# Fourth unit's values between two halves of the next unit's transposes: a change of order in a five-engine pipeline

## The chip, the cores and the metric

The kernel runs on one core of a Trainium2 chip. Times are device microseconds of that core, from the launch's first to its last instruction. One core has five engines with instruction queues of their own, which are executed in order: TensorE (PE in the profile, with weight loads as PEld), VectorE (DVE), ScalarE (ACT), GpSimd (POOL) and SyncE (SP, which issues transfers here). They wait for each other through semaphores.

## The reference

128 sequences of 32 rows of 256 numbers go through two layers; a context of 257 rows belongs to each sequence. Everything is float32 but the ternary feed-forward part.

```python
x = x + cross_attention_0(layernorm(x), ctx)      # one head, 257 keys
x = x + causal_self_attention_0(layernorm(x))     # 32 keys
x = x + ffn_0(layernorm(x))                       # quantised, 256 -> 1024 -> 256, gelu
x = x + cross_attention_1(layernorm(x), ctx)      # 16 heads of 16, 257 keys
x = x + local_attention_1(layernorm(x))           # a window of 5
x = x + experts_1(layernorm(x))                   # 8 experts, top 2, capacity
```

The change lies in `cross_attention_1`: for each head, `attn = softmax(q @ k.T / 4)` and `ctx = attn @ v`.

## The kernel before

**Tiles and slots.** A tile is 128 rows, that is 4 sequences; there are 32. All layers but the experts run in one loop of slots that is written out in full: in slot s each engine does steps of several tiles at once, each tile at another depth of the network (`at(s + 3, c0_scores)` is the first layer's cross attention of tile s + 3, `at(s - 1, s1_q)` the last self attention of tile s - 1). The five engines have a list of steps each, in functions named `slot(s)`, and these lists, written by hand, are the order of the work. The experts follow the loop, in blocks of 128 tokens. `at(t, step, *unit)` calls the step if tile t exists.

**Units.** The second layer's cross attention of a tile is done in four units, one per sequence. Of a unit TensorE makes the scores (`unit_scores`, L1252, into four banks of PSUM), VectorE the row maxima in two halves (`unit_max`, L1788), ScalarE the exponentials of four groups of heads (`unit_probs`, L1426), TensorE transposes them in two halves of two groups (`unit_probs_T`, L1260), ScalarE copies each half out of PSUM (L1430), and TensorE multiplies with the values (`unit_values`, L1271: 64 matmuls of 128x32 by 17 columns in the profile, into one bank per unit). VectorE adds the last key (`unit_own`, L815) and inverts the sums (`unit_inverse`, L821), GpSimd scales (`unit_scaled`, L933) and VectorE turns the result (`unit_turned`, L825). The scores of a unit go into the banks of the unit before, so they wait for its copied transposes.

**Around the change.** In slot s, TensorE has the scores of unit 0 of tile s + 1, then values 2 and 3 of tile s, the products and scores of the last self attention (`s1_v_scores`, L714 and L765), the transposes of the first cross attention (`c0_norm_T`, L1100), the two halves of unit 0's transposes with the first self attention's transposes between them (`s0_norm_T`, L1167), then `c0_q` and the scores of unit 1. `s0_norm_T` writes the bank of value 3 and so waits until `unit_own` has read it. VectorE has in the same place the maxima of unit 0, `unit_own` and `unit_inverse` of units 2 and 3, the absolute maximum of the feed-forward's hidden row (`ff_hidden_scale`, L1740 to L1745), `unit_turned` of unit 2, the masking of the last self attention (`s1_masked`, L800, L802), and the quantising of the hidden row (`ff_quantise_hidden`, L1750, L1752). ScalarE has the gelu of the hidden row, a table load, the exponentials and the copies.

**GpSimd's queue** holds behind the scaling of units 2 and 3 the routing entries of a tile for the experts (`scatter_behind`, two indirect DMAs at L1566, in later slots only), the last key's values, three bias additions and the inverse deviations (L909), of which `router_rstd` is read by VectorE's `ro_norm` (L797). SyncE loads the contexts of a later tile when `unit_own` has ended the unit that used the buffer.

Of the kernel before, what the change touches and what calls it, by code (L numbers as in the profile page):

```python
# [490 lines left out]
def stack_phase(nc, first, t_in, const, logits, ps, constants, consts_loaded, zero, contexts, w2, w2_in, table, table_in, tab_i, places, places_in, rt,  # L491
# [206 lines left out]
    def at(t, step, *unit):  # L698

        name = step.__name__  # L700
        left = CLOSING.get(name, int(name in ("unit_own", "unit_inverse", "unit_scaled", "unit_turned") and unit[0] >= 2))
        if 0 <= t < tiles - left:
            step(t, *unit)
# [256 lines left out]
    with nc.Block() as block:  # L960
# [88 lines left out]
        def _(pe):  # L1049
# [235 lines left out]
            def slot(s):  # L1285
# [28 lines left out]
                at(s + 2, ff_up1)  # L1314
                at(s + 1, unit_scores, 0)
                at(s, unit_values, 2)
                at(s, unit_values, 3)
                at(s - 1, s1_v_scores)
                at(s + 4, c0_norm_T)
                at(s + 1, unit_probs_T, 0, 0)  # L1320
                at(s + 3, s0_norm_T)
                at(s + 1, unit_probs_T, 0, 1)
                at(s + 4, c0_q)
                at(s + 1, unit_scores, 1)
                at(s + 3, s0_qkv)
# [4 lines left out]
            for s in SLOTS:  # L1330
                slot(s)
# [282 lines left out]
        def _(dve):  # L1614
# [205 lines left out]
            def slot(s):  # L1820
# [27 lines left out]
                at(s + 1, unit_max, 0, 0)  # L1848
                at(s + 1, unit_max, 0, 1)
                at(s, unit_own, 2)  # L1850
                at(s, unit_own, 3)
                at(s, unit_inverse, 2)
                at(s, unit_inverse, 3)
                at(s + 2, ff_hidden_scale)
                at(s, unit_turned, 2)
                at(s - 1, s1_masked)
                if s == tiles - 2:
# [25 lines left out]
            for s in SLOTS:  # L1883
                slot(s)
# [522 lines left out]
```

## Time and profile before

| | |
|---|---|
| median of 3 runs | 1426.5 us (1425.46 to 1429.1) |
| the profiled execution | 1423.56 us |
| its span in the profile | 1421.7 us |
| TensorE matmuls busy | 1344.6 us, 95% |
| VectorE, ScalarE, GpSimd busy | 863.1, 780.4, 647.8 us |
| mean granted TensorE clock | 0.985 of full speed |

The profile is of one execution. Busy time is the union of an engine's instructions; the ends of matmuls are modelled, so that a row of matmuls can overlap the next by a tenth or so. In a timeline a row is a run of equal instructions: start, length, engine, line, and in brackets the idle time before it with what ended it; "issue" is idle time for which the profile shows no cause. The tile loop ends shortly after 850 us, the experts' phase takes the rest.

### The profile page before, as it was taken

To read this page: it belongs to the slowest core of one execution; us is meant where nothing else is said; L and a number is where in the kernel's file an instruction comes from. 1 tells how busy PE (TensorE), PEld (TensorE's weight loads), DVE (VectorE), ACT (ScalarE), POOL (GpSimd) and SP (SyncE) were. 2 spreads that over 40 slices of the span, in tenths; PEclk is the share of its full clock that TensorE was granted. 3 is DMA by queue.
4 is the path that set the end of the run, shared out by engine and by line. 5 is a ranking of instruction groups with operands and counts; after the bars stand their busy time and mean duration, and the time that the engine had idled before them with its cause. 6 is when DMAs were issued, how large, how long until landed. Compare 5 with 4: busy or idle time off the path is not lost. (4 is left out here: it accounts for less than half of the span.)

```text
span 1421.7 us, 51433 instructions
## 1 busy us (share of the span) xinstructions
PE 1344.6 (95%) x19870; PEld 1133.9 (80%) x19903; DVE 863.1 (61%) x3111; ACT 780.4 (55%) x1855; POOL 647.8 (46%) x1195
## 2 busy tenths in 40 slices
PE   8789999999999988999999978999999999999996
PEld 6467777777777767777777756899999999999995
DVE  5679999999988878899999965333111111111110
ACT  1588888888877777888888865321111111111111
POOL 1234444443454545554555543466544434443442
PEclk9899999999999999999999988999999999999999
DMA  9424444343433333343333314666666666666662
GB/s 328 162 75 117 124 114 125 106 125 105 120 117 93 115 111 98 103 134 105 115 108 106 112 69 149 220 182 186 174 178 178 188 182 180 184 184 184 181 181 56
DMA packets 91179, 201.77 MB, mean 142 GB/s; under 512 B 13568, under 2 KB 48128, under 8 KB 79840
## 3 DMA queue, kind: packets, MB, share of 16 engines
q1 hardware_dynamic: 72304, 176.97, 38.4%
q0 software_dynamic: 15680, 18.69, 7.4%
q10 hardware_dynamic: 2992, 3.28, 0.7%
q8 instruction: 142, 2.33, 0.7%
q14 instruction: 61, 0.50, 0.1%
HBM read 180.88 MB, written 18.29 MB: 140 GB/s over the span
## 5 line engine op out<-in xcount | busy, mean ns | idle before, releaser
L2165 ACT ACTIVATE heT<-ps 128x512 f32<-128x512 f32 x142 | 84.7, 597 | 412.0 <-PE ps L2091 383.5
L2091 PEld LDWEIGHTS ps<-xeT,w_block 128*128 128x128 f32 x2272 | 264.6, 192 | 3.7 <-issue 0.2
L2091 PE MATMUL ps<-xeT,w_block 128*128 128x128 f32 x2272 | 266.1, 275 | 0.0
L2078 PE MATMUL ps<-contexts,heT 128*128 x1136 | 257.5, 379 | 1.6 <-DVE ye L1972 1.6
L1426 ACT ACTIVATE x_prob<-ps,x_nmax 128x257 f32<-128x257 f32 x512 | 210.7, 473 | 67.3 <-DVE x_nmax L1788 64.3
L2078 PEld LDWEIGHTS ps<-contexts,heT 128*128 128x128 f32 x1136 | 210.1, 190 | 27.5 <-issue 2.0
L1788 DVE TENSOR_REDUCE x_nmax<-ps 128x2 f32<-128x514 f32 x256 | 169.2, 682 | 15.8 <-PE ps L1252 14.1
L1260 PE MATMUL ps<-constants,x_prob 128*128 128x128 f32 x1024 | 153.1, 281 | 8.4 <-ACT x_prob L1426 7.2
L1430 ACT ACTIVATE x_probT<-ps 128x512 f32<-128x512 f32 x256 | 147.0, 622 | 10.6 <-PE ps L1260 6.3
L1971 DVE COPY to_ix<-places 128x1 uint32 x71 | 10.9, 154 | 231.5 <-PE ps L2078 223.0
L2206 POOL TENSOR_TENSOR rt_hold<-constants 128x1 f32<-128x1 f32 x143 | 34.4, 240 | 225.3 <-DVE ye L1972 124.2
L1260 PEld LDWEIGHTS ps<-constants,x_prob 128*128 128x128 f32 x1024 | 120.1, 144 | 21.0 <-ACT x_prob L1426 14.4
L933 POOL TENSOR_TENSOR x_scaled<-x_own,x_rinv 128x64 f32<-128x64 f32 x128 | 36.3, 294 | 207.4 <-DVE x_rinv L821 207.0
L2212 POOL DMA_INDIRECT out<-ye,to_ix x71 | 113.0, 1591 | 28.5 <-issue 24.0
L1271 PEld LDWEIGHTS ps<-contexts,x_probT 128*32 128x32 f32 x8192 | 90.2, 110 | 39.7 <-ACT ffn_hidden L1396 15.2
L1271 PE MATMUL ps<-contexts,x_probT 128*32 128x17 f32 x8192 | 93.1, 186 | 12.3 <-issue 10.8
L1252 PE MATMUL ps<-contexts,query_blocks 32*64 32x257 f32 x2048 | 89.0, 403 | 11.3 <-ACT x_probT L1430 8.9
L1990 DVE COPY xeT<-ps 128x256 f32<-128x256 f32 x71 | 30.1, 424 | 85.5 <-PE ps L2069 85.4
L2209 POOL DMA_INDIRECT xe<-xnorm,from_ix x69 | 69.0, 1000 | 22.4 <-issue 20.3
L1550 POOL TENSOR_TENSOR x_lastv<-contexts,x_prob 128x68 f32<-128x68 f32 x128 | 44.1, 344 | 60.7 <-ACT x_prob L1426 60.3
L1252 PEld LDWEIGHTS ps<-contexts,query_blocks 32*64 32x64 f32 x2048 | 30.2, 130 | 44.4 <-ACT x_probT L1430 28.1
L907 POOL TENSOR_TENSOR self_var_eps<-self_moments,epsilon 128x1 f32<-128x1 f32 x64 | 12.1, 189 | 88.9 <-DVE self_moments L793 88.9
(280 smaller groups left out, 2714.4 us busy)
## 6 DMA issues: line engine op xcount, KB each, us to landing
w_block<-in_m_w SPq DMA_DIRECT2D x71, 1024.0 KB
contexts<-in_cn SPq DMA_DIRECT2D x112, 272.0 KB
contexts<-in_cT SPq DMA_DIRECT2D x112, 257.0 KB
contexts<-in_m_w SPq DMA_DIRECT2D x8, 1024.0 KB
contexts<-in_cn SPq DMA_DIRECT2D x4, 1088.0 KB
contexts<-in_lastk SPq DMA_DIRECT2D x32, 136.0 KB
contexts<-in_cT SPq DMA_DIRECT2D x4, 1028.0 KB
xin<-in_x SPq DMA_DIRECT2D x32, 128.0 KB, 2.1
```

Of the source, the lines that this page charges most:

```text
L1252: i = mm(ps[h * HS:(h + 1) * HS, r, 0:KEYS], qblk[t % 2][r * GD:(r + 1) * GD, h, u, :, :].rearrange("p e q -> p (e q)"), cT[t % RING][r * ...
L1260: i = tr(ps[:, r, n * P:(n + 1) * P], p1[u % 2][:, r, n * P:(n + 1) * P], ident[:])
L1271: i = mm(b[rows_of, r * DH1:(r + 1) * DH1], p1T[u % 2][:, r, n, rows_of], cn_heads[t % RING][:, u, n, column, :], start=n == 0, stop=n == ...
L1426: A(p1[u % 2][:, r, :], ps[:, r, 0:KEYS], ACT.Exp, bias=nmax1[u % 2][:, r:r + 1]).then_inc(e1_ok.handle, 1)
L1430: A(p1T[u % 2][:, 2 * j:2 * j + 2].rearrange("p r k t -> p r (k t)"), ps[:, 2 * j:2 * j + 2, 0:KT * P], ACT.Copy).then_inc(t1_ok.handle, 1)
L1550: tt(lastv[u % 2][:].rearrange("p (r d) -> p r d", r=RG), lastk[t % RING][:, u, :].rearrange("p (r d) -> p r d", r=RG), p1[u % 2][:, :, KE ...
L1788: v_.tensor_reduce(nmax1[u % 2][:, 2 * j:2 * j + 2], ps[:, 2 * j:2 * j + 2, 0:KEYS], AX, ALU.max, negate=True).then_inc(m1_ok.handle, 1)
L2078: t = mm(ps[:, 3, 0:D], heT[b][:, k, :], w2[:, e, k, :], start=k == 0, stop=k == FK - 1)
L2091: t = mm(ps[:, half, at:at + P], w1[b][:, k, f * P:(f + 1) * P], xeT[b][:, k, :], start=k == 0, stop=k == H - 1)
L2165: A(heT[b][:, half * FK // 2:(half + 1) * FK // 2, :].rearrange("p k t -> p (k t)"), ps[:, half, :], ACT.Gelu).then_inc(heT_ok.handle, 1)
L2209: g.indirect_dma_start(xe[b][:], None, sources[round_of(u, n)], bass.IndirectOffsetOnAxis(ap=from_ix[b][:], axis=0)).then_inc(xe_in[b], 16)
L2212: g.indirect_dma_start(sums[round_of(u, n)], bass.IndirectOffsetOnAxis(ap=to_ix[b][:], axis=0), ye[b][:], None, compute_op=ALU.add).then_i ...
```

## The change

On TensorE, `unit_values` of unit 3 is moved from behind unit 2's to the place between the two halves of the next unit's transposes, and `s0_norm_T`, which stood in that place, behind the second half. On VectorE, `ff_hidden_scale` is moved ahead of `unit_own` of unit 3, and with that ahead of both inverses.

```diff
@@ slot(s) of TensorE
                 at(s + 1, unit_scores, 0)
                 at(s, unit_values, 2)
-                at(s, unit_values, 3)
                 at(s - 1, s1_v_scores)
                 at(s + 4, c0_norm_T)
                 at(s + 1, unit_probs_T, 0, 0)
+                at(s, unit_values, 3)
+                at(s + 1, unit_probs_T, 0, 1)
                 at(s + 3, s0_norm_T)
-                at(s + 1, unit_probs_T, 0, 1)
                 at(s + 4, c0_q)
@@ slot(s) of VectorE
                 at(s, unit_own, 2)
+                at(s + 2, ff_hidden_scale)
                 at(s, unit_own, 3)
                 at(s, unit_inverse, 2)
                 at(s, unit_inverse, 3)
-                at(s + 2, ff_hidden_scale)
                 at(s, unit_turned, 2)
```

TensorE's queue in the middle of the loop, before. L1252 are the scores of unit 0, L1271 the values of units 2 and 3, L1260 the halves of the transposes, L1167 is `s0_norm_T`:

```order
L1252 MATMUL ps<-contexts,query_blocks 64x257 x8
L1271 MATMUL ps<-contexts,x_probT 32x17 x64
L714 MATMUL ps<-w_a_Wv,self_normT 128x256 x2
L765 MATMUL ps<-self_normT,self_qT 32x32 x8
L1100 MATMUL ps<-constants,cross_norm 128x128 x2
L1260 MATMUL ps<-constants,x_prob 128x128 x4
L1167 MATMUL ps<-constants,self_norm 128x128 x2
L1260 MATMUL ps<-constants,x_prob 128x128 x4
L714 MATMUL ps<-cross_normT,x_A 128x128 x4
```

And the same place in TensorE's queue now:

```order
L1252 MATMUL ps<-contexts,query_blocks 64x257 x8
L1271 MATMUL ps<-contexts,x_probT 32x17 x32
L714 MATMUL ps<-w_a_Wv,self_normT 128x256 x2
L765 MATMUL ps<-self_normT,self_qT 32x32 x8
L1100 MATMUL ps<-constants,cross_norm 128x128 x2
L1260 MATMUL ps<-constants,x_prob 128x128 x4
L1271 MATMUL ps<-contexts,x_probT 32x17 x32
L1260 MATMUL ps<-constants,x_prob 128x128 x4
L1167 MATMUL ps<-constants,self_norm 128x128 x2
L714 MATMUL ps<-cross_normT,x_A 128x128 x4
```

The 64 matmuls of two units (one of these is two in the profile) have become two runs of 32 with other work between them, and L1167 has gone behind the second half.

VectorE's queue in one slot, as a difference; L815 is `unit_own`, L821 `unit_inverse`, L1740 to L1745 are `ff_hidden_scale`:

```order
-L815 TENSOR_TENSOR x_own<-ps,x_lastv 128x68 x2
-L821 RECIPROCAL x_rinv<-x_own 128x4 x2
-L1740 TENSOR_REDUCE ffn_absmax<-ffn_hidden 128x1
-L1742 TENSOR_SCALAR ffn_absmax<-ffn_absmax 128x1
-L1744 RECIPROCAL ffn_qscale<-ffn_absmax 128x1
-L1745 TENSOR_SCALAR ffn_dequant<-ffn_absmax,fw_scale 128x1
+L815 TENSOR_TENSOR x_own<-ps,x_lastv 128x68
+L1740 TENSOR_REDUCE ffn_absmax<-ffn_hidden 128x1
+L1742 TENSOR_SCALAR ffn_absmax<-ffn_absmax 128x1
+L1744 RECIPROCAL ffn_qscale<-ffn_absmax 128x1
+L1745 TENSOR_SCALAR ffn_dequant<-ffn_absmax,fw_scale 128x1
+L815 TENSOR_TENSOR x_own<-ps,x_lastv 128x68
+L821 RECIPROCAL x_rinv<-x_own 128x4 x2
```

The four operations of the hidden row now stand ahead of the fourth unit's `unit_own`, and both inverses behind it.

## Rows read from the trace of the kernel before

**Rows 1.** The page: busy time of the engines, and a DMA queue (packets, MB, share).

```profile
PE 1344.6 (95%) x19870; PEld 1133.9 (80%) x19903; DVE 863.1 (61%) x3111; ACT 780.4 (55%) x1855; POOL 647.8 (46%) x1195
...
q8 instruction: 142, 2.33, 0.7%
```

**Rows 2.** Timeline of TensorE at L1201 in four slots: start, length, instructions.

```profile
237.10 0.28 PE L1201 MATMUL ps<-identb,ffn_xq 128*128 128x128 bf16 x2
...
336.47 0.28 PE L1201 MATMUL ps<-identb,ffn_xq 128*128 128x128 bf16 x2
...
604.62 0.28 PE L1201 MATMUL ps<-identb,ffn_xq 128*128 128x128 bf16 x2
...
803.72 0.28 PE L1201 MATMUL ps<-identb,ffn_xq 128*128 128x128 bf16 x2
```

**Rows 3.** Timeline of TensorE and VectorE in a slot with a gap.

```profile
550.85 0.28 PE L1201 MATMUL ps<-identb,ffn_xq 128*128 128x128 bf16 x2
...
553.60 1.18 PE L1271 MATMUL ps<-contexts,x_probT 128*32 128x17 f32 x108
556.73 0.37 PE L1271 MATMUL ps<-contexts,x_probT 128*32 128x17 f32 x20 [1.95 <-issue]
...
578.29 0.28 PE L1201 MATMUL ps<-identb,ffn_xq 128*128 128x128 bf16 x2
...
560.74 0.87 DVE L1750 TENSOR_SCALAR ffn_hidden<-ffn_hidden,ffn_qscale 128x1024 f32<-128x1024 f32 x1
```

**Rows 4.** DMA view of 554 to 557 us: queue, packets, MB.

```profile
q8 instruction: 1, 0.02, 2.8%
```

**Rows 5.** Timeline of TensorE in a slot without a gap.

```profile
239.85 1.33 PE L1271 MATMUL ps<-contexts,x_probT 128*32 128x17 f32 x128
241.11 1.13 PE L714 MATMUL ps<-w_a_Wv,self_normT 128*128 128x256 f32 x4
...
242.71 0.63 PE L1260 MATMUL ps<-constants,x_prob 128*128 128x128 f32 x4
243.17 0.38 PE L1167 MATMUL ps<-constants,self_norm 128*128 128x128 f32 x2
243.41 0.66 PE L1260 MATMUL ps<-constants,x_prob 128*128 128x128 f32 x4
...
249.22 0.33 PE L1260 MATMUL ps<-constants,x_prob 128*128 128x128 f32 x1 [0.21 <-ACT x_prob L1426]
```

**Rows 6.** Timeline of ScalarE in the same slot: exponentials of units 0 and 1.

```profile
241.80 1.55 ACT L1426 ACTIVATE x_prob<-ps,x_nmax 128x257 f32<-128x257 f32 x4
...
248.32 0.84 ACT L1426 ACTIVATE x_prob<-ps,x_nmax 128x257 f32<-128x257 f32 x2 [0.62 <-DVE x_nmax L1788]
```

**Rows 7.** Timeline of VectorE in the same slot.

```profile
241.33 0.35 DVE L815 TENSOR_TENSOR x_own<-ps,x_lastv 128x68 f32<-128x68 f32 x2
241.60 0.29 DVE L821 RECIPROCAL x_rinv<-x_own 128x4 f32<-128x4 f32 x2
...
243.31 0.19 DVE L1745 TENSOR_SCALAR ffn_dequant<-ffn_absmax,fw_scale 128x1 f32<-128x1 f32 x1
...
243.93 0.19 DVE L800 SCALAR_TENSOR_TENSOR self_masked<-ps,constants 128x32 f32<-128x32 f32 x1 [0.28 <-ACT self_val L890]
...
244.26 0.78 DVE L1750 TENSOR_SCALAR ffn_hidden<-ffn_hidden,ffn_qscale 128x1024 f32<-128x1024 f32 x1
```

**Rows 8.** GpSimd: timeline of the same slot, L1566's line, timeline of a later slot.

```profile
241.90 0.54 POOL L933 TENSOR_TENSOR x_scaled<-x_own,x_rinv 128x64 f32<-128x64 f32 x2 [1.84 <-DVE x_rinv L821]
...
L1566 POOL DMA_INDIRECT table<-rt_entries,rt_place x40: 955/1040/1302, 393.2 to 852.3; - x40
...
689.68 0.57 POOL L909 TENSOR_TENSOR router_rstd<-router_var_eps,minus_half 128x1 f32<-128x1 f32 x1
```

**Rows 9.** Timeline of VectorE in that later slot.

```profile
690.35 0.76 DVE L797 TENSOR_SCALAR x_norm<-x,router_moments,router_rstd 128x256 f32<-128x256 f32 x1
...
693.62 0.69 DVE L1788 TENSOR_REDUCE x_nmax<-ps 128x2 f32<-128x514 f32 x1
```

## The prediction, made before the changed kernel was run

> **What bounds the kernel now.** I read the page first. TensorE is busy 95% of the span [rows 1], so a gain must remove a pause of TensorE, and one new wait in its queue is enough for a loss. Next I read TensorE's timeline at an instruction that each slot of the tile loop holds once (L1201). Four slots between 237.10 and 336.47 take 99.4 us, 24.8 each; eight between 604.62 and 803.72 take 199.1, 24.9 each; but the ten from 336.47 to 604.62 take 268.2, 26.8 each [rows 2]. At 24.8 those ten would take 248: **20 us are lost there**. The timeline of such a slot shows where. Values 2 and 3 (L1271, 128 matmuls in a run) stop after the 108th, and the rest follows at 556.73, behind 1.95 us put down to "issue", that is to nothing the profile shows [rows 3]. Then the DMA view of 554 to 557 us: it holds one packet of the instruction queue [rows 4]; the page counts 142 of them with 2.33 MB, 16.4 KB each [rows 1]. So TensorE most likely ran out of instructions: 128 matmuls pass in 1.33 us [rows 5], with one weight load to a matmul (19,903 to 19,870 in the page [rows 1]), the densest run that I saw.
>
> In a slot without such a gap other engines bind the order around the change. TensorE starts value 2 at 239.85, the self-attention's products at 241.11 and the first half of the transposes at 242.71 [rows 5]. ScalarE's exponentials start at 241.80; two take 0.84 and four 1.55, so the second ends at 242.64 and the fourth at 243.35 [rows 6]. The first half starts 0.07 behind the second, and the second half, at 243.41, 0.06 behind the fourth: **both halves stand on ScalarE's heels**, and value 3 fills TensorE's time before the first. VectorE is nearly full too: between own value 2 at 241.33 and masking at 243.93 it idles 0.28 [rows 7]. ScalarE waits 0.62 for its next maxima before 248.32, and TensorE 0.21 for ScalarE before 249.22 [rows 5, 6]. VectorE, ScalarE and TensorE are one chain here, almost without slack.
>
> **The change part by part.** No instruction is added or removed.
>
> *The gaps.* In [rows 3] the matmuls behind the gap ran 3.13 behind value 2's start (553.60 to 556.73). Before them stand 108 pairs, 216 instructions. In the new order the first 216 are value 2 (128), products (20 pairs, 40), cross transposes (4), the half of the transposes (8) and 18 pairs of value 3. That place comes about 3.5 behind value 2's start (next paragraph), later than 3.13, so the instructions are there. I take all gaps as gone, with what followed them: **-20 us**. Bounds: 0, if they have another cause, and -20.
>
> *TensorE.* A value takes half of 241.11 - 239.85, 0.63. The products and the cross transposes took 1.60 (241.11 to 242.71); now they follow value 2 at 240.48 and end at 242.08. The first half still waits for its exponentials until 242.71: 0.63 of new idle time. It takes 0.46 (to 243.17), and **value 3 runs from 243.17 to 243.80**, where it used to end at 241.1. The second half, s0_norm_T and c0_q follow, and the next scores start 0.6 later than before. The 0.21 at 249.22 and VectorE's lateness cover that, so it is not the term that counts.
>
> *VectorE.* Own value 3 ran at 241.50 (two in 0.35), and both inverses were done at 241.89 [rows 7]. Now own value 3 stands behind ff_hidden_scale, whose four operations took 241.8 to 243.50; they move up and end about 243.2. It then waits for value 3: 243.80, 0.07 for the last result (1.33 against 1.26) and 0.1 of hand-over, 243.97. The first inverse is ready 0.27 later and GpSimd's scaling starts at about 244.35, takes 0.27 (0.54 for two [rows 8]), VectorE turns the result (L825) from 244.65, and masking starts about 244.82 in place of 243.93: **+0.9**. Quantising, the maxima of unit 1, the exponentials at 248.32 and the transposes at 249.22 follow without slack and move by 0.9, and the slot with them. Does a late VectorE lengthen a slot one for one? The slot of [rows 3] says so: L1750 starts 9.89 behind its L1201, 2.73 more than the 7.16 of the clean slot (244.26 [rows 7], less its L1201 at 237.10 [rows 2]), and the slot takes 27.44, 2.6 over 24.8. Lower bound 0.6, TensorE's own delay; upper bound 1.1, if the hand-overs take twice as long.
>
> *GpSimd.* The scaling of units 2 and 3 moves from 241.90 to 244.35, 2.4 us, and all that is queued behind it as well. In slots without table entries there is room. But L1566 is issued 40 times from 393.2 us on, with a median of 1.04 [rows 8], two to a slot: 17 slots up to 830. They stand between the scaling and the router's inverse deviation, which then starts at 689.68 and ends at 690.25 [rows 8], with VectorE's router normalisation at 690.35 on its heels and the maxima of unit 2 at 693.62 [rows 9]. Now the deviation ends at 692.7, the normalisation starts 2.35 later, and the maxima, 3.27 behind it in a full queue, too. What ScalarE and TensorE have to give behind them is a few tenths. I take **2.2** for such a slot (bounds 0.9, if this queue has hidden slack, and 2.5).
>
> The sum: 12 slots from 90 to 387 us by 0.9 = 10.8; 17 slots by 2.2 = 37.4; gaps -20. **+28**. The last slots of the loop, in which the engines are half empty, and the experts' phase, whose order stays, count nothing. The profiled execution took 1423.6 (span 1421.7) and would take 1452; the median of the runs, 1426.5, is 2.9 above it: **1454.5**.
>
> SyncE's loads of a tile's fourth batch wait for own value 3, so they go out 2.5 us later; their buffers are for a tile several slots on: no cost. s0_norm_T writes value 3's bank and waits for own value 3 (read by 244.15); it stands there at 244.26, just covered. Were it not, c0_q behind it would slip by tenths.
>
> **A rule that speaks against the first term.** The gap lies in a run of 256 instructions and beside a 16 KB packet of the instruction queue [rows 3 to 5]. The Trainium skill, "Runtime: NRT & Kernel Launch", section "Instruction fetch mechanics", says that the sequencer fetches a block of 16 KiB, 256 instructions, while it executes the one before, and that crossing a border between blocks is mostly hidden. The packet's size agrees; hiding does not fit 1.95 us. By that rule the gaps have another cause and may stay: the sum would be the +48 of the delays.
>
> **The rivals.** *A: the gaps decide* (faster). Own value 3's lateness is absorbed, since GpSimd waited 1.84 before its scaling [rows 8] and could catch up, and only TensorE's idle time counts: 0.6 less the 0.21 of 249.22 and what else it waits, say 0.3 in 29 slots, +9, with -20 for the gaps: **1415**. It decides if VectorE's masking comes no more than 0.3 later. For it: the gaps are the largest loss in view, and thinning the dense run is what would end them. Against: VectorE's 0.28 of idle time. *B: no GpSimd delay.* 0.9 in all 29 slots is 26, less 20: +6, **1433**. For it: GpSimd is busy 46% [rows 1]. Against: 0.10 us between the deviation and its reader. *C: the gaps stay,* as by the rule above: +48, **1475**. *D: the change does not do what it says:* value 3 runs later and nobody waits for it, while the gaps turn up elsewhere; **1426**.
>
> **How the numbers follow.** The forecast (1442 to 1466) 0.52; A 0.15; B 0.15; C 0.10; D 0.08. Faster or slower is meant by over 0.3%, 4.3 us, about what a measurement of this kernel tells from no change: faster 0.15, within it 0.08, slower 0.77. The range is 1422 to 1472: it leaves out A and most of C, and takes in the bounds (12 by 0.6 and 17 by 0.9, less 20, is +2.5; 12 by 1.1 and 17 by 2.5, with a third of the gaps left, is +42).
>
> **What would show it.** In the profile after: no "issue" gap over 0.5 us at L1271 or L765 between 336 and 605; TensorE waiting 0.6 for ScalarE before the first half; on VectorE two new waits, for value 3 at L815 (0.7) and for GpSimd at L825 (0.3 or more); in slots with L1566, VectorE waiting over 1 us for the router's deviation; slots of 25.6, and of 27 with entries. The forecast is wrong if L1750 starts no later behind L1201 than 7.2, if slots with entries are no longer than others, or if the gaps stay.

## The result, and the profile after

The changed kernel takes 1467.65 us (median of 4 runs, 1462.09 to 1469.84), the kernel before on the same chip 1425.98 (4 runs, 1423.0 to 1429.1): a ratio of 1.0287, 95% interval 1.026 to 1.0314. It is **slower by 41.7 us**. The forecast was 1454.5 in a range of 1422 to 1472: the side and the range hold, and 13 us are missing in the sum. The profiled execution took 1467.5 us with a span of 1465.7, 44.0 more than before.

The page after: engines, the instruction queue, then groups with busy time, mean ns, and idle time before them:

```profile
PE 1368.3 (93%) x19902; PEld 1135.3 (77%) x19903; DVE 879.8 (60%) x3111; ACT 783.3 (53%) x1855; POOL 641.3 (44%) x1195
...
q8 instruction: 142, 2.33, 0.7%
...
L1426 ACT ACTIVATE x_prob<-ps,x_nmax 128x257 f32<-128x257 f32 x512 | 211.1, 474 | 111.8 <-DVE x_nmax L1788 108.3
...
L1260 PE MATMUL ps<-constants,x_prob 128*128 128x128 f32 x1024 | 156.6, 282 | 30.6 <-ACT x_prob L1426 30.4
...
L1271 PE MATMUL ps<-contexts,x_probT 128*32 128x17 f32 x8192 | 96.7, 187 | 1.7 <-ACT ffn_hidden L1396 0.3
```

Two waits have grown and one has gone. ScalarE's idle time before its exponentials, nearly all of it for VectorE's maxima, is 111.8 us (67.3 before), and TensorE's before the transposes, nearly all for the exponentials, is 30.6 (8.4 before). TensorE's idle time at the values, 12.3 us before with 10.8 of it "issue", is down to 1.7. The instruction queue moved the same 142 packets as in [rows 1]: what was fetched did not change, only what TensorE did meanwhile.

Timeline of TensorE at L1201, which answers to [rows 2]:

```profile
169.76 0.28 PE L1201 MATMUL ps<-identb,ffn_xq 128*128 128x128 bf16 x2
...
274.64 0.28 PE L1201 MATMUL ps<-identb,ffn_xq 128*128 128x128 bf16 x2
...
597.51 0.28 PE L1201 MATMUL ps<-identb,ffn_xq 128*128 128x128 bf16 x2
...
624.10 0.28 PE L1201 MATMUL ps<-identb,ffn_xq 128*128 128x128 bf16 x2
...
652.98 0.28 PE L1201 MATMUL ps<-identb,ffn_xq 128*128 128x128 bf16 x2
```

The first two rows are four slots apart: 26.22 each, where the same slots took 24.70 before. A usual slot with table entries takes 26.59 (597.51 to 624.10); the next one takes 28.88. From one L1201 to the next, the 44.0 us divide like this: the start and the first two slots +2.5; the 12 slots up to the first table entries 296.95 before and 312.85 now, **+15.9**; the 17 slots with entries 443.4 before and 467.9 now, **+24.5**; everything behind them +1.1. The +2.5 at the start is not shown to be the change's: the first two slots had a mean granted clock of 0.81 and 0.88 here and 0.86 and 1.00 before, and in the first experiment, which leaves the loop alone, they took as long as here (19.9 and 25.3 us).

A slot without entries on TensorE (this answers to [rows 5]):

```profile
251.18 0.74 PE L1271 MATMUL ps<-contexts,x_probT 128*32 128x17 f32 x64
251.85 1.13 PE L714 MATMUL ps<-w_a_Wv,self_normT 128*128 128x256 f32 x4
...
254.00 0.66 PE L1260 MATMUL ps<-constants,x_prob 128*128 128x128 f32 x4 [0.40 <-ACT x_prob L1426]
254.59 0.74 PE L1271 MATMUL ps<-contexts,x_probT 128*32 128x17 f32 x64
255.26 0.66 PE L1260 MATMUL ps<-constants,x_prob 128*128 128x128 f32 x4
...
259.81 1.16 PE L714 MATMUL ps<-x_W,x_outT 128*128 128x128 f32 x8 [0.60 <-DVE x_outT L825]
...
262.05 0.66 PE L1260 MATMUL ps<-constants,x_prob 128*128 128x128 f32 x4 [0.21 <-ACT x_prob L1426]
```

The values have become two runs of 64, the first half of the transposes now waits 0.40 for ScalarE, and a wait of 0.60 for VectorE's L825 is new. The same slot on VectorE and GpSimd, for [rows 7, 8]:

```profile
255.38 0.23 DVE L815 TENSOR_TENSOR x_own<-ps,x_lastv 128x68 f32<-128x68 f32 x1 [0.88 <-PE ps L1271]
...
256.16 0.25 DVE L825 STREAM_TRANSPOSE x_outT<-x_scaled 128x64 f32<-128x64 f32 x1 [0.34 <-POOL x_scaled L933]
256.33 0.15 DVE L800 SCALAR_TENSOR_TENSOR self_masked<-ps,constants 128x32 f32<-128x32 f32 x1
...
256.62 1.25 DVE L1750 TENSOR_SCALAR ffn_hidden<-ffn_hidden,ffn_qscale 128x1024 f32<-128x1024 f32 x1
257.90 1.10 DVE L1752 TENSOR_SCALAR ffn_hq<-ffn_hidden 128x1024 bf16<-128x1024 f32 x1
258.92 0.68 DVE L1788 TENSOR_REDUCE x_nmax<-ps 128x2 f32<-128x514 f32 x1
...
255.83 0.55 POOL L933 TENSOR_TENSOR x_scaled<-x_own,x_rinv 128x64 f32<-128x64 f32 x2 [4.44 <-DVE x_rinv L821]
...
256.59 0.73 POOL L913 TENSOR_TENSOR x_bias<-x,r_x_bo 128x256 f32<-128x256 f32 x1
257.28 1.17 POOL L913 TENSOR_TENSOR self_x_bias<-x,r_a_bv 128x256 f32<-128x256 f32 x1
```

And from the kernel before, in the slot of [rows 7], the maxima and the two additions:

```profile
246.09 0.68 DVE L1788 TENSOR_REDUCE x_nmax<-ps 128x2 f32<-128x514 f32 x1
...
243.76 0.73 POOL L913 TENSOR_TENSOR x_bias<-x,r_x_bo 128x256 f32<-128x256 f32 x1
244.44 1.18 POOL L913 TENSOR_TENSOR self_x_bias<-x,r_a_bv 128x256 f32<-128x256 f32 x1
```

Take each start less its slot's L1201 (248.43 here, 237.10 before). Masking (L800) stands at 7.90 where it stood at 6.83: 1.07 later. The maxima behind the quantising stand at 10.49 where they stood at 8.99: 1.50 later, and 1.52 is what the slot is longer. **Between the two, VectorE lost another 0.43 us that no wait in its rows explains: L1750 took 1.25 in place of 0.78** [rows 7]. It runs beside two GpSimd additions (L913), which are now queued behind the late scaling. Before, the first of them began 0.50 ahead of L1750 and was nearly over (243.76 to 244.49, against 244.26); now both start together. This holds for ten of the 12 slots without entries. In all 17 slots with entries the entries push the additions further back: L1750 takes 0.74 or 0.75 there, and the additions meet L854 and L275 in place of it. In the slot from 624.10 these two took 0.86 and 0.71, against 0.58 and 0.18 in the one from 604.62 before.

### The profile page after: what moved, and what is told of

Same layout as the page of the kernel before. It is cut to its first block and busy times, and to the rows that moved or that the text cites. A ratio compares the mean times of both kernels' runs of the same rounds, so it can differ in the third digit from the quotient of the medians.

```text
span 1465.7 us, 51465 instructions
## 1 busy us (share of the span) xinstructions
PE 1368.3 (93%) x19902; PEld 1135.3 (77%) x19903; DVE 879.8 (60%) x3111; ACT 783.3 (53%) x1855; POOL 641.3 (44%) x1195
## 5 line engine op out<-in xcount | busy, mean ns | idle before, releaser
L1426 ACT ACTIVATE x_prob<-ps,x_nmax 128x257 f32<-128x257 f32 x512 | 211.1, 474 | 111.8 <-DVE x_nmax L1788 108.3
L1260 PE MATMUL ps<-constants,x_prob 128*128 128x128 f32 x1024 | 156.6, 282 | 30.6 <-ACT x_prob L1426 30.4
L1260 PEld LDWEIGHTS ps<-constants,x_prob 128*128 128x128 f32 x1024 | 118.3, 144 | 50.2 <-ACT x_prob L1426 45.5
L1271 PEld LDWEIGHTS ps<-contexts,x_probT 128*32 128x32 f32 x8192 | 91.7, 111 | 34.8 <-ACT ffn_hidden L1396 15.3
L1271 PE MATMUL ps<-contexts,x_probT 128*32 128x17 f32 x8192 | 96.7, 187 | 1.7 <-ACT ffn_hidden L1396 0.3
L1252 PE MATMUL ps<-contexts,query_blocks 32*64 32x257 f32 x2048 | 90.8, 411 | 6.8 <-ACT x_probT L1430 5.0
L1252 PEld LDWEIGHTS ps<-contexts,query_blocks 32*64 32x64 f32 x2048 | 30.5, 132 | 39.3 <-ACT x_probT L1430 20.7
L907 POOL TENSOR_TENSOR self_var_eps<-self_moments,epsilon 128x1 f32<-128x1 f32 x64 | 12.3, 192 | 91.4 <-DVE self_moments L793 91.4
```

Source lines behind the costliest of these rows:

```text
L1252: i = mm(ps[h * HS:(h + 1) * HS, r, 0:KEYS], qblk[t % 2][r * GD:(r + 1) * GD, h, u, :, :].rearrange("p e q -> p (e q)"), cT[t % RING][r * ...
L1260: i = tr(ps[:, r, n * P:(n + 1) * P], p1[u % 2][:, r, n * P:(n + 1) * P], ident[:])
L1271: i = mm(b[rows_of, r * DH1:(r + 1) * DH1], p1T[u % 2][:, r, n, rows_of], cn_heads[t % RING][:, u, n, column, :], start=n == 0, stop=n == ...
L1426: A(p1[u % 2][:, r, :], ps[:, r, 0:KEYS], ACT.Exp, bias=nmax1[u % 2][:, r:r + 1]).then_inc(e1_ok.handle, 1)
```

## Experiments

Each section is one question. The kernel before ran beside each on the same chip: a median of 1428.64 (13 runs) beside the experiments of the first three sections, 1425.4 (13) beside the two with the fourth addition moved, and 1426.69 (18) beside the others. The ratios are to these runs; they were worked out from the single runs, and differ from the quotient of the two medians by up to 0.15%.

### Are the gaps made by where the program's instructions lie?

Nothing of the loop is touched. 32 more warming matmuls stand ahead of it, which moves every later instruction of TensorE to another place in the fetched program:

```diff
-            keep_busy(13)
+            keep_busy(45)
```

> The kernel before with 32 more idle-time matmuls ahead of the tile loop, which move every instruction behind them by 128 places in TensorE's stream (two matmuls and two weight loads each); the order in the loop stays. Theory 1 (the gaps are a late block of instructions, and the border between blocks drifts slowly through the dense run of values 2 and 3): the slots with gaps are other ones. The border lies 128 places earlier in the stream's pattern, so the gaps leave the slots between 336 and 605 us and come back, if at all, at the very start and towards the end of the loop, in some 4 to 6 slots instead of 10; the tile loop gets 8 to 12 us shorter, and the whole some 5 us shorter, since the added matmuls may cost a few us at the start. Theory 2 (the gaps come from what the slots in the middle do, loads or table entries): the same ten slots of 25 to 28.5 us, and the time of before or slower by the added matmuls, up to +7 us.

Measured: 1425.59 us (10 runs), ratio 0.9992 (0.9969 to 1.0015). The start is 12.3 us longer, but the 30 slots up to the last take 744.1 us where they took 755.1. From 204 to 675 us there is no gap over 0.12 at L1271 and the slots take 24.5 to 25.1. Other gaps have come: one of 1.39 at L1271 in the slot from 178.8, and up to 1.16, at several lines, in each of the six slots from 675 us to the loop's last. Rows of TensorE's timeline in this run (a slot that held a gap in its old place, then two of the new ones):

```profile
551.88 0.28 PE L1201 MATMUL ps<-identb,ffn_xq 128*128 128x128 bf16 x2
576.65 0.28 PE L1201 MATMUL ps<-identb,ffn_xq 128*128 128x128 bf16 x2
...
732.24 0.25 PE L765 MATMUL ps<-self_normT,self_qT 128*32 128x32 f32 x3 [0.82 <-issue]
758.42 0.32 PE L765 MATMUL ps<-self_normT,self_qT 128*32 128x32 f32 x12 [1.16 <-issue]
```

The loop got 11 us shorter, as expected, but the whole did not change: the added matmuls cost 12.3 us and not the few that I had allowed.

The same list of steps, the same data and waits, and the gaps lie elsewhere. So they come from the place of the instructions in the fetched program, not from the steps. That is what the first term of the sum rests on. The traces show it more directly, too. All runs together hold 46 "issue" gaps of over 0.6 us in the loop. Every one of them ends 1.17 to 1.50 us behind the landing of a packet of the instruction queue, though such packets come some 6 us apart; for the gap of [rows 3], the packet moved from 554.11 to 555.46 and the matmuls went on at 556.73. And three of the runs below (the kernel before with three operations moved, and the first two with value 3 ahead of both halves) have the most complete records of TensorE. If one counts its matmuls and weight loads from the start of the program, all 15 such gaps of these runs lie at a multiple of 256 plus 193 or 194, under two different orders of its steps.

### What does each half of the change do alone?

VectorE's half on the kernel before (TensorE keeps its old order):

```diff
                 at(s, unit_own, 2)
+                at(s + 2, ff_hidden_scale)
                 at(s, unit_own, 3)
                 at(s, unit_inverse, 2)
                 at(s, unit_inverse, 3)
-                at(s + 2, ff_hidden_scale)
```

> The kernel before with the VectorE half of the change alone: the hidden row's scale ahead of own value 3, TensorE's order as before. Theory 1 (what costs time is how late own value 3, and with it GpSimd's scaling, is): own value 3 moves by 1.7 us, scaling starts 1.7 later, masking about 0.3 to 0.5 later, so slots without gaps take 25.1 to 25.3 in place of 24.7, slots with table entries 25.5 to 26, and the gaps of before stay in their ten slots; +8 to +18 us over before. Theory 2 (only TensorE's new idle time costs): VectorE's order costs nothing, within 3 us of before.

Measured: 1441.05 us (4 runs), ratio 1.01 (1.006 to 1.0139). Slots without entries take 25.23, 0.53 more than before. Rows of VectorE and GpSimd in one of them (its L1201 is at 241.37):

```profile
248.29 0.15 DVE L800 SCALAR_TENSOR_TENSOR self_masked<-ps,constants 128x32 f32<-128x32 f32 x1
...
248.57 1.26 DVE L1750 TENSOR_SCALAR ffn_hidden<-ffn_hidden,ffn_qscale 128x1024 f32<-128x1024 f32 x1
249.87 1.10 DVE L1752 TENSOR_SCALAR ffn_hq<-ffn_hidden 128x1024 bf16<-128x1024 f32 x1
...
247.79 0.54 POOL L933 TENSOR_TENSOR x_scaled<-x_own,x_rinv 128x64 f32<-128x64 f32 x2 [3.46 <-DVE x_rinv L821]
...
248.55 0.73 POOL L913 TENSOR_TENSOR x_bias<-x,r_x_bo 128x256 f32<-128x256 f32 x1
249.24 1.18 POOL L913 TENSOR_TENSOR self_x_bias<-x,r_a_bv 128x256 f32<-128x256 f32 x1
```

L1750 starts 7.20 behind L1201, where it stood at 7.16 before. I had expected masking 0.3 to 0.5 later; it is 0.09 later (6.92 against 6.83), and L1750 0.04. What is new is the length of L1750, 1.26, since the additions now start where it starts. A slot's 0.53 is this stretch and no more. The old gaps are there, up to 1.95 us. Slots with entries and without a gap take 25.6 to 26.7, where they took 24.5 to 25.2, and in two of them VectorE waits 0.77 for the router's deviation: this half alone is enough to bring the delay of GpSimd's queue.

TensorE's half alone, that is the changed kernel with VectorE's old list:

```diff
                 at(s, unit_own, 2)
-                at(s + 2, ff_hidden_scale)
                 at(s, unit_own, 3)
                 at(s, unit_inverse, 2)
                 at(s, unit_inverse, 3)
+                at(s + 2, ff_hidden_scale)
```

> The changed kernel with VectorE's order of before: own value 3 and the inverses ahead of the hidden row's scale, TensorE as changed. Theory 1 (own value 3 waits for value 3 at 2.4 us later, and VectorE's queue stands behind it): the 1.7 us of the hidden row's scale now follow the wait, masking comes 2.3 to 2.6 us later than before and slots without entries take 27.0 to 27.6; in all 10 to 25 us slower than the changed kernel. No issue gaps, as in the changed kernel. Theory 2 (TensorE's own idle time is the cost, VectorE's order hardly matters): within 3 us of the changed kernel.

Measured: 1467.9 us (4 runs), ratio 1.0282 (1.025 to 1.0313). I expected 10 to 25 us more than the changed kernel; it takes the same. VectorE and GpSimd in a slot without entries:

```profile
255.58 0.23 DVE L815 TENSOR_TENSOR x_own<-ps,x_lastv 128x68 f32<-128x68 f32 x1 [2.50 <-PE ps L1271]
...
257.99 0.75 DVE L1750 TENSOR_SCALAR ffn_hidden<-ffn_hidden,ffn_qscale 128x1024 f32<-128x1024 f32 x1
258.78 0.69 DVE L1752 TENSOR_SCALAR ffn_hq<-ffn_hidden 128x1024 bf16<-128x1024 f32 x1
...
257.47 0.72 POOL L913 TENSOR_TENSOR self_x_bias<-x,r_a_bv 128x256 f32<-128x256 f32 x1
```

L815 waits 2.50 with the hidden row behind it, and L1750 starts 9.36 behind L1201, 1.2 later than in the changed kernel. But by then the additions are nearly over: L1750 takes 0.75 and L1752 0.69, 0.91 less together, and the slots come to 26.21 again. In the slots without entries, VectorE's half of the change bought back the lateness, and the collision with GpSimd took it away. That the whole comes out equal as well is in part chance: with TensorE's half alone the slots with entries take 27.0 to 27.7, more than the usual 26.6 to 27.4 of the changed kernel, but the granted clock falls in none of them before the loop's last, while the changed kernel has four of 28.8 to 30.5.

### Is it GpSimd's queue in the slots with table entries?

The changed kernel, with the entries moved behind the inverse deviation of the router:

```diff
                 at(s + 1, unit_scaled, 3)
-                scatter_behind(s, s + 1, 3)
                 at(s + 2, unit_last, 0)
...
                 at(s - 1, ro_rstd)
+                scatter_behind(s, s + 1, 3)
```

> The changed kernel with GpSimd's two table entries of a slot issued behind the router's inverse deviation instead of ahead of the biases. Theory 1 (in slots with entries GpSimd's queue makes VectorE wait for that deviation, and the four slots of 27.4 to 30.5 us, in which TensorE then idles twice and gets half its clock, come from it): slots with entries take 25.3 to 26.2 in place of 26.6 to 26.9, none is over 27 but the last ones, the granted clock stays at 1.0 inside the loop, and the whole is 12 to 25 us faster than the changed kernel (1443 to 1456). Theory 2 (entries are covered, and all slots are long for VectorE's sake alone): within 4 us of the changed kernel, the long slots stay.

Measured: 1453.91 us (4 runs), ratio 1.0179 (1.0151 to 1.0208), 13.7 less than the changed kernel. Most slots without entries stay at 26.20, those with entries take 25.9 to 27.0 up to the loop's last, 28.15. The longest slots of the changed kernel (28.8 to 30.5) do not occur. The additions are back in their place, though: L1750 takes 1.25 in all 17 slots with entries, so this run trades one delay for the other. From the profiles, 10.1 of the 14.9 us that these 17 slots gain lie in the four slots that were overlong, and 4.8 in the other 13. What the changed kernel does in one of the four:

```profile
632.49 1.46 POOL L1566 DMA_INDIRECT table<-rt_entries,rt_place  x1 [0.29 <-POOL rt_waiting L1564]
634.25 0.97 POOL L1566 DMA_INDIRECT table<-rt_entries,rt_place  x1 [0.30 <-issue]
...
637.22 0.57 POOL L909 TENSOR_TENSOR router_rstd<-router_var_eps,minus_half 128x1 f32<-128x1 f32 x1
...
637.90 0.75 DVE L797 TENSOR_SCALAR x_norm<-x,router_moments,router_rstd 128x256 f32<-128x256 f32 x1 [0.78 <-POOL router_rstd L909]
...
637.89 0.66 PE L1260 MATMUL ps<-constants,x_prob 128*128 128x128 f32 x4 [0.97 <-ACT x_prob L1426]
...
639.84 0.71 PE L714 MATMUL ps<-router,router_normT 128*128 128x8 f32 x4 [0.84 <-DVE x L830]
```

The windows behind it; the columns are the stretch and its length, the busy times of PE, PEld, DVE, ACT and POOL, and then the granted clock, DMA share and GB/s:

```profile
639.00:640.00 1.00, 0.16 (x2) 0.19 (x2) 0.93 (x5) 1.00 (x3) 0.00 (x0) 1.00 0.39 134
640.00:641.00 1.00, 1.00 (x20) 0.91 (x27) 0.91 (x9) 0.42 (x1) 0.46 (x2) 0.57 0.37 128
641.00:642.00 1.00, 1.00 (x20) 0.24 (x16) 0.34 (x3) 0.41 (x2) 0.28 (x1) 0.50 0.05 16
642.00:643.00 1.00, 1.00 (x12) 0.43 (x12) 0.98 (x2) 0.19 (x1) 0.00 (x0) 0.50 0.00 0
```

The entries hold up the deviation, and VectorE's normalisation waits 0.78 for it. This is the queue that the prediction named. The four slots of this kind have 0.68 to 1.41 of it; of the 13 other slots with entries one has 0.78, nine have 0.12 to 0.14 or 0.60, and three have none. TensorE idles 0.97 before 637.89 and 0.84 before 639.84. Then the granted clock falls, to 0.50 in two of the windows: TensorE runs at 1.2 in place of 2.4 GHz, and the slot takes 28.88. A fall of this kind is in four of the 17 slots, each behind two idle stretches close together. Its price shows in a twin: the slot from 516.50 has the same two stretches (0.97 and 0.85) and kept a granted clock of 1.00; it took 27.40, 1.48 less.

### Do the additions beside L1750 cost the rest?

The changed kernel, with three GpSimd operations taken ahead of the wait for the scaling:

```diff
                 at(s + 4, s0_bias)
+                at(s + 2, q1_bias)
+                at(s, s1_bias)
+                at(s - 1, ro_rstd)
                 at(s + 1, unit_scaled, 2)
...
                 at(s + 2, unit_last, 0)
-                at(s + 2, q1_bias)
-                at(s, s1_bias)
-                at(s - 1, ro_rstd)
```

> The changed kernel with GpSimd's two bias additions and the router's inverse deviation issued ahead of the scaling of units 2 and 3, in the time in which GpSimd is idle there (4.4 us); nothing else differs. Theory 1 (the changed kernel loses 1.0 us a slot by the late masking on VectorE and another 0.5 because GpSimd's delayed additions run beside VectorE's quantising, L1750 1.25 instead of 0.75 us, and in slots with entries the deviation is late): L1750 takes about 0.75 and L1752 about 0.7, slots without entries take 25.3 to 25.8 in place of 26.2, slots with entries 25.3 to 26.0, the half clock inside the loop is gone, and the whole is 1435 to 1448. Theory 2 (the lengths of L1750 follow from VectorE's own operands, and GpSimd has no part in it): L1750 stays at 1.25 or goes with masking, slots without entries stay at 26.2; only slots with entries gain.

Measured: 1438.47 us (4 runs), ratio 1.008 (1.0054 to 1.0105), 29 less than the changed kernel. Slots without entries take 25.47, those with entries 25.9 to 26.8 up to the loop's last, 27.33, and the granted clock stays at 1.0 in the loop before that last slot. L1750 did not shorten as I had expected; a row of another addition stands beside it:

```profile
254.86 1.26 DVE L1750 TENSOR_SCALAR ffn_hidden<-ffn_hidden,ffn_qscale 128x1024 f32<-128x1024 f32 x1
256.15 0.69 DVE L1752 TENSOR_SCALAR ffn_hq<-ffn_hidden 128x1024 bf16<-128x1024 f32 x1
...
254.84 0.73 POOL L913 TENSOR_TENSOR cross_x_bias<-xin,r_x_bv 128x256 f32<-128x256 f32 x1
```

The fourth addition of the list, which I had not moved, had slipped into the place. So I moved that too:

```diff
-                at(s + 5, c0_bias)
                 at(s + 2, unit_last, 1)
+                at(s + 5, c0_bias)
```

> The changed kernel with the three GpSimd operations moved ahead of the scaling, and now the last addition that still stood beside L1750 (cross_x_bias, L913) moved too, behind the next last-key product. Theory of a lock: L1750 starts 0.02 behind that addition and ends 0.55 behind its end, 1.26 in all; with nothing beside it, it takes 0.75 in every clean slot, L1752 stays at 0.69, masking doesn't move. VectorE's maxima come 0.5 earlier, the clean slots take 24.9 to 25.1 in place of 25.47, the kernel about 1428. Rival, the length of L1750 has to do with when it runs, not with the addition: it keeps 1.2, slots of 25.47, 1438.

Measured: 1427.02 us (11 runs), ratio 1.001 (0.9995 to 1.0025). The slots without entries take 24.96. Over 29 slots L1750 takes 0.744 in the mean. One slot (its L1201 is at 238.02):

```profile
245.92 0.15 DVE L800 SCALAR_TENSOR_TENSOR self_masked<-ps,constants 128x32 f32<-128x32 f32 x1
...
246.21 0.75 DVE L1750 TENSOR_SCALAR ffn_hidden<-ffn_hidden,ffn_qscale 128x1024 f32<-128x1024 f32 x1
246.99 0.69 DVE L1752 TENSOR_SCALAR ffn_hq<-ffn_hidden 128x1024 bf16<-128x1024 f32 x1
```

Masking is exactly as late as in the changed kernel, 7.90 behind L1201. Only GpSimd's order differs from it, and 40.6 us are gone. Not all of this is the collision at L1750, which the changed kernel had in ten slots only: the router's deviation comes early and the clock does not fall before the loop's last slot, either. The slots without entries are where the collision stands alone, and there 26.22 became 24.96.

### What is the same move worth without the change?

The kernel before, with the first of these two edits:

> The kernel before with the same move on GpSimd: two bias additions and the router's deviation ahead of the scaling of units 2 and 3. Theory 1 (the two engines slow each other when they run additions and quantising at once): L1752 goes from 1.10 to about 0.7, scaling starts up to 0.5 later, which nobody waits for; slots without gaps take 24.2 to 24.6 in place of 24.7, the gaps stay in ten slots or more, and the whole is 3 to 12 us faster than before. Theory 2 (no such effect): within 3 us of before, or slower by the later scaling.

Measured: 1418.64 us (9 runs), ratio 0.9957 (0.993 to 0.9984). Slots without entries take 24.16, and L1752, which had 0.94 us in the mean, 0.75. The gaps stay, up to 2.1 us in ten slots, and the granted clock falls behind five of them. The collision cost the kernel before something too, at L1752.

### Can the gaps go without the lateness?

Value 3 stands ahead of both halves, behind the products and the cross transposes. VectorE inverts unit 2's sums first, and takes unit 3's behind the hidden row's maximum:

```diff
-                at(s, unit_values, 3)
                 at(s - 1, s1_v_scores)
                 at(s + 4, c0_norm_T)
+                at(s, unit_values, 3)
                 at(s + 1, unit_probs_T, 0, 0)
-                at(s + 3, s0_norm_T)
                 at(s + 1, unit_probs_T, 0, 1)
+                at(s + 3, s0_norm_T)
...
                 at(s, unit_own, 2)
-                at(s, unit_own, 3)
                 at(s, unit_inverse, 2)
-                at(s, unit_inverse, 3)
                 at(s + 2, ff_hidden_scale)
+                at(s, unit_own, 3)
+                at(s, unit_inverse, 3)
```

> The kernel before with value 3 moved only behind the products and the cross transposes, ahead of both halves of the next unit's transposes, and the first self attention's transposes behind both; on VectorE own value 2, its inverse, the hidden row's scale, own value 3, its inverse. TensorE then has no new idle time (values 0.63, products and transposes 1.60, value 3 0.63, the first half at 242.7 as before). Theory 1 (gaps: a block of instructions used up too fast): 256 instructions from value 2 on now take 2.9 instead of 1.3 us, so the largest issue gap falls from 1.95 to under 1.0 and the sum over the ten slots from 15 to under 6; GpSimd's additions come 1.6 later and stretch L1750 as in the run with VectorE's half alone, +0.4 to +0.6 a slot; the whole within 10 us of before. Theory 2 (the gaps belong to something else): gaps of 1.3 to 1.95 us stay, and the whole is 10 to 20 us slower than before.

Measured: 1435.11 us (6 runs), ratio 1.0079 (1.0045 to 1.0112). Slots without entries take 24.33, and no gap at L1271 is over 0.73. But slots with entries take 26.1 to 28.2, with TensorE waiting up to 1.21 before the router's product, as in the changed kernel, and the granted clock falls in five of them. With the three GpSimd operations moved as well, and the last-key product between the two scalings:

> The same split order with GpSimd's additions and the router's deviation ahead of the scaling, and the last key's product of unit 0 between the scalings of units 2 and 3. Theory 1: both remedies add up: no gap over 1 us, L1752 at 0.7, masking at most 0.2 later, slots of 24.2 to 24.7 everywhere up to 790 us; the whole 1398 to 1415, faster than the kernel before by 1 to 2%. Theory 2 (VectorE's order or own value 3 behind the hidden row's scale costs as much as is won): 1420 or more.

Measured: 1410.02 us (6 runs), ratio 0.9882 (0.9857 to 0.9908). And with the fourth addition moved too:

> The fastest version so far (1410) with the same addition moved behind the next last-key product. Lock: L1750 1.12 becomes 0.75. But in clean slots TensorE has no idle time at all (24.33), so they gain at most 0.1; slots with entries, where TensorE still waits 0.5 for ScalarE's exponentials, gain some tenths in 17 slots: 1405 to 1410. Rival: no change within 0.3 per cent either way, if the entries' slots wait for something else than VectorE's quantising.

Measured: **1404.93 us** (4 runs, 1399.82 to 1409.34), ratio 0.9864 (0.9829 to 0.99), the fastest version. From 165 to 286 us TensorE has no idle stretch over 0.1, in slots of 24.34 to 24.43; gaps of up to 0.96 at L1271 are left in some later ones, and slots with entries take 24.3 to 25.8 up to the loop's last, 26.68. The edit that these two share:

```diff
                 at(s + 4, s0_bias)
+                at(s + 2, q1_bias)
+                at(s, s1_bias)
+                at(s - 1, ro_rstd)
                 at(s + 1, unit_scaled, 2)
+                at(s + 2, unit_last, 0)
                 at(s + 1, unit_scaled, 3)
                 scatter_behind(s, s + 1, 3)
-                at(s + 2, unit_last, 0)
-                at(s + 2, q1_bias)
-                at(s, s1_bias)
-                at(s - 1, ro_rstd)
```

The numbers side by side (us; slots without entries; L1750 in such a slot):

| kernel | median | ratio | slot | L1750 |
|---|---|---|---|---|
| before | 1425.98 | 1 | 24.70 | 0.78 |
| changed | 1467.65 | 1.0287 | 26.22 | 1.25 |
| VectorE's half alone | 1441.05 | 1.01 | 25.23 | 1.26 |
| TensorE's half alone | 1467.9 | 1.0282 | 26.21 | 0.75 |
| changed, entries behind the deviation | 1453.91 | 1.0179 | 26.20 | 1.25 |
| changed, three operations moved | 1438.47 | 1.008 | 25.47 | 1.26 |
| changed, fourth addition moved too | 1427.02 | 1.001 | 24.96 | 0.75 |
| before, three operations moved | 1418.64 | 0.9957 | 24.16 | 0.77 |
| value 3 ahead of both halves | 1435.11 | 1.0079 | 24.33 | 0.74 |
| the same, three operations moved | 1410.02 | 0.9882 | 24.33 | 1.12 |
| the same, fourth addition moved too | 1404.93 | 0.9864 | 24.34 | 0.74 |

## Why the prediction was right in sign and short in size

**The gaps: right.** No "issue" gap is left at L1271 or L765. The eight slots from 387.2 to 604.6 us had 19 us over 24.8 each, against 20 in the sum for the whole stretch. In two of them the granted clock fell to 0.50 behind the gap, which that number contains. Moving the program, the packets and the count of 256 show the cause. The Trainium skill, "Runtime: NRT & Kernel Launch", section "Instruction fetch mechanics", gives blocks of 16 KiB and 256 instructions, and the trace agrees; that crossing a border between them is mostly hidden does not hold in this kernel's dense runs, where up to 2.1 us stand open. Rival C, built on it, falls.

**TensorE: right, and not the term that counts.** The first half waits 0.40 for ScalarE where I had 0.63. Value 3 follows the first half, and the second half starts 0.67 behind value 3, where 0.63 was worked out.

**VectorE: this term failed, 1.50 in place of 0.9.** Its first steps hold. L815 waits 0.88 (0.7 forecast), L825 0.34 (0.3), and masking is 1.07 late (0.9, upper bound 1.1). The step that failed reads "quantising, the maxima of unit 1 ... follow without slack and move by 0.9". That the slot grows with VectorE's lateness one for one holds here (1.50 and 1.52), though the slot of [rows 3] could not show it, since TensorE's own gap was in it. But the step took L1750's length as fixed at 0.78. The length hangs on what GpSimd does at that moment, and the same late scaling pushed GpSimd's additions onto it. In 12 slots the difference is 15.9 us where the sum had 10.8; since two of these slots had gaps before, worth 1.2, the term itself is about 17. With all additions out of the way the changed order costs 0.26 in a slot, because L1752 and L854, too, are then shorter than they were before the change; so part of what I took for VectorE's full queue was waiting for GpSimd. The fairer comparison is with the kernel before and three operations moved (24.16): against that the order costs 0.80 in a slot, near the 0.9 of the sum.

**GpSimd's queue: right in mechanism; the size has some luck in it.** The 13 slots with entries that are not overlong take 26.86 in the mean, 2.1 over 24.8, where the sum had 2.2. The router's deviation ends 13.1 behind L1201 in most of them, where it ended at 11.0 before: 2.1 later, as worked out. But VectorE waits over 1 us for it, as was forecast, in one slot of the 17 only, and 0.60 or less in 12 of the 13 usual ones. VectorE is late by its own path, through the masking and the longer L854 and L275, and comes to the normalisation little before the deviation does. With the deviation out of the way (three operations moved) usual slots with entries still take 25.9 to 26.8, some 0.7 less. The sum had this second path at 0.9.

**What was left out: the four slots in which TensorE's clock falls, about 9 us.** They take 118.7 together, 11.3 over four usual ones; the last of them was already 2.2 over 24.8 before. Not all of the 9 is the clock: two of the slots exceed their twin by 1.48 and 1.43, and the other two, with 6.8 us at the half clock, can have lost at most half of that each, 3.4 (an estimate); they hold longer idle stretches as well (1.48, and 1.29 with 0.56). No term of mine let a new wait cost more than its own length.

**The sum again, in span:** gaps -19, slots without entries +15.9, slots with entries 17 by 2.06 = +35, the overlong slots +9, the first slots +2.5, the end +1.1, together +44.5 against 44.0 measured, since slots of before differ a little from 24.8. Forecast were -20, +10.8 and +37.4. So the sum is short by 5 for VectorE and by 1 for the gaps, had nothing for the overlong slots (9) nor for the start and the end (3.6), and had 2 too much for GpSimd's queue.

**The rivals.** A (gaps decide) had its turning point at masking 0.3 late; it is 1.07. B (no GpSimd delay) is refuted by VectorE's waits for the deviation and by the run with the entries behind it, 13.7 us faster. D falls with the gaps.

**What stays open.** Why a packet of instructions comes too late in some slots and in time in others, with the same dense run in each, was not worked out; the runs show that the border between blocks has to fall in or near that run. How much of the 13.7 us is the clock and how much the queue was not separated beyond the 10.1 and 4.8 above. What makes the clock fall is open too: the slot from 516.50 of the changed kernel kept a granted clock of 1.00 behind the same two idle stretches that others paid for.

## What to carry to other kernels

When a step is moved behind a wait, follow the neighbour engine's queue one step further than the wait: what that engine does next now starts later, and may start on top of a wide VectorE operation that had been free of it. Two orders with the same lateness differed by 2.8% here through GpSimd's queue alone, so look at the length of the same row before and after, not only at its start. And a gap of "issue" in a dense run of small matmuls went here when wide work was put between them (none over 0.96 us was left in the fastest version, where there had been 1.95); the gain stayed only where the moved step's readers were not yet waiting.

## What the runs showed of the hardware

**VectorE and GpSimd hold each other up, instruction by instruction.** In the changed kernel GpSimd's first addition ends at 257.32 (256.59 and 0.73), and L1750, started at 256.62, ends at 257.87, 0.55 later. The second addition, started at 257.28, ends at 258.45, 0.58 behind L1750's end, after 1.17 in place of 0.73. L1752 ends at 259.00, 0.55 behind that. It is a chain of turns, not a shared rate: the first addition of the chain keeps the 0.73 that it takes elsewhere. Other runs fit: L1750 ends 0.55 behind the addition's end in the run of VectorE's half (249.28 to 249.83) and with three operations moved (255.57 to 256.12). The kernel before fits as well: there L1750 (244.26 to 245.04, [rows 7]) also ends 0.55 behind the first addition (244.49). So its length is what is left of the addition at its start, plus 0.55: 0.23 and 0.55 before, 0.70 and 0.55 in the changed kernel. Where no addition runs beside it, it takes 0.75. The Trainium skill, "SBUF — State Buffer", section "Who interferes with whom", says that the two engines share one pair of ports, and that a `tensor_scalar` of VectorE in a mode that uses both of its port pairs, and a GpSimd instruction, exclude each other: the first gets the pair for its whole length and the other is blocked. The trace agrees in the order and in the turns, for these rows of 128x1024 against additions of 128x256. It differs by some 0.2 us: a row blocked to the end of the other would end 0.75 behind it, its length alone, and ends 0.55 behind. Which mode L1750 runs in, no run here shows.

**Idle TensorE can cost more than its idle time.** The changed kernel's granted clock fell to 0.50 for 3.4 or 6.8 us behind pairs of idle stretches of 0.5 to 1.5 us. A single stretch was enough in other runs: one of 1.50 and one of 1.84 in the kernel before (the slots from 440.04 and 494.98), and one of 1.21 with value 3 ahead of both halves. But one of 1.95 in the kernel before, and another of 1.21 in that other run, were not followed by a fall, so the length alone does not decide it. With three operations moved, single stretches of up to 1.07 us left it at 1.0. The price of a fall of 3.4 us can be read where slots have the same idle stretches with and without it: 28.88 and 28.83 against 27.40 in the changed kernel, 27.70 against 26.21 with value 3 ahead of both halves, 1.4 to 1.5 us each.

**TensorE can run out of instructions.** In the kernel before it stood still for up to 1.95 us in, or shortly behind, its run of 128 small matmuls with a weight load each, until 1.27 to 1.46 us behind the landing of a 16 KB packet of the instruction queue (11 gaps of over 0.6 us).
